# Queries of six head groups as row products of three fp32r terms, turned by transposes

### Which function is being tuned?

```python
h = _layernorm(x) * (1 + ca) + sa                    # x: (4, 256, 512) fp32
q = rms_norm(h @ Wq + bq, gq)                        # Wq, Wk, Wv: (512, 4096)
k = rms_norm(h @ Wk + bk, gk)
v = h @ Wv + bv                                      # 32 heads of 128
attn = softmax(q @ k^T / sqrt(128))                  # per head
x = x + ga * ((attn @ v) @ Wo + bo)
h = _layernorm(x) * (1 + cb) + sb
x = x + gb * (h @ W^T + bias + lora(h))
```

### What does the change do?

Pairs 0, 1, 14 and 15 keep their direct queries. The other twelve pairs form six groups of two pairs (four heads). For a group, ScalarE and VectorE split the query weights into `q_split` (double buffered), TensorE computes the own tokens' rows for all four heads as three fp32r terms over four tiles, 12 matmuls with 512 columns moving, ScalarE copies the bank into `q_rows`, and TensorE turns the four 128x128 blocks with transposes. The gain of those queries moves from VectorE to ScalarE. The order of TensorE changes: keys 2, 3 and 4 follow each other, the rows of a group come behind the keys of its second pair (for the first group behind pair 4), and the transposes behind the next key pair. Three value chunks instead of five are loaded among the keys.

```diff
--- before.py
+++ after.py
...
@@ -35,7 +35,7 @@
 SPLIT = 4
 BANKS = 4
 WV_SLOTS = 8
-EARLY_WV = 5
+EARLY_WV = 3
 WO_RAW = 4
 WO_SPLIT = 2
 V_SPLIT = WV_SLOTS - WO_SPLIT
...
@@ -47,6 +47,9 @@
 HALVED = (0, KT - 1)
 
 WEIGHED = (2, 2, 2, KT - 1)
+
+DIRECT_Q = (0, 1, PAIRS - 2, PAIRS - 1)
+GROUPS = range(1, NG - 1)
 
 SA, CA, GA, SB, CB, GB = range(6)
 LATE = (GA, GB, SB, CB)
...
@@ -85,6 +88,9 @@
 
         kT = sb("kT", [P, H, S])
         qT = sb("qT", [P, H, OWN])
+
+        with nc.sbuf_tensor("q_split", [P, 2, 2, KT, HPG * HD], F32R) as q_split:
+            pass
         v = sb("v", [P, NG, TT, GW])
         w_raw = sb("w_raw", [P, RAW * 2 * KT * HD])
         w_hi = sb("w_hi", [P, SPLIT * 2 * KT * HD], F32R)
...
@@ -157,7 +165,8 @@
 
         bank = [ctx.enter_context(nc.psum_tensor(f"bank{i}", [P, 512], F32)) for i in range(8)]
         xT_bank, shift_bank, scale_bank = bank[2:4], bank[6:8], bank[4:6]
-        k_bank, q_bank = bank[0:BANKS], bank[4:8]
+        k_bank, row_bank, column_bank = bank[0:BANKS], bank[7], bank[5]
+        Q_BANK = {0: bank[4], 1: bank[6], PAIRS - 2: bank[6], PAIRS - 1: bank[4]}
         rms_bank, rk_bank = bank[3], bank[2]
         s_bank, t_bank, o_bank, sum_bank, v_bank = bank[0:2], bank[2:4], bank[4], bank[5], bank[6:8]
         O_BANK = {H - 2: bank[0], H - 1: bank[1]}
...
@@ -212,8 +223,14 @@
             return k_bank[j if n < 2 else (n // 2 + 1) % BANKS][:, j * S:(j + 1) * S]
 
         def q_place(n):
-            j = n % 2
-            return q_bank[j if n < 2 else (n // 2 + 1) % BANKS][:, j * OWN:(j + 1) * OWN]
+            p, j = divmod(n, 2)
+            if p not in DIRECT_Q:
+                return column_bank[:, n % HPG * OWN:(n % HPG + 1) * OWN]
+            return (bank[5] if n == 1 else Q_BANK[p])[:, j * OWN:(j + 1) * OWN]
+
+        def wq_part(p, part):
+            g, j = divmod(p, 2)
+            return q_split[:, g % 2, part, :, j * 2 * HD:(j + 1) * 2 * HD].rearrange("p k (j n) -> p j k n", j=2)
 
         def v_slot(c):
             return c if c < WV_SLOTS else (c - WV_SLOTS) % V_SPLIT
...
@@ -292,7 +309,8 @@
             for n in range(WO_RAW):
                 load_wo(n)
             sp.dma_start(row_bc[:, :, :], rows.rearrange("(o a) d -> o a d", o=1).to_broadcast([P, 2, D])).then_inc(rows_in, 16)
-            sp.wait_ge(q_mm, PAIRS)
+            sp.wait_ge(q_mm, len(DIRECT_Q))
+            sp.wait_ge(wq_lo, 2 * len(GROUPS))
             sp.wait_ge(w_lo_done, H - 2)
             load_mod2(0)
             for c in range(WV_SLOTS, WV_SLOTS + LEAD):
...
@@ -356,7 +374,10 @@
 
             def square_q(p):
 
-                act.wait_ge(q_mm, p + 1)
+                if p in DIRECT_Q:
+                    act.wait_ge(q_mm, DIRECT_Q.index(p) + 1)
+                else:
+                    act.wait_ge(q_turned, p // 2)
                 g = p // 2
                 after(act, q_summed, g - 2)
                 into = squared_q[g % 2] if g else acc_q
...
@@ -386,30 +407,86 @@
             hi_head(3)
             act.wait_ge(small_in, 16)
             def load_queries(p):
-                slot = SLOT["q", p]
-                act.wait_ge(q_mm, p - RAW // 2 + 1)
+                slot, held = SLOT["q", p], p - RAW // 2
+                if held in DIRECT_Q:
+                    act.wait_ge(q_mm, DIRECT_Q.index(held) + 1)
+                else:
+                    act.wait_ge(wq_lo, held - 1)
                 act.dma_start(raw_pair[:, slot], wq[p]).then_inc(raw_in[slot], 16)
 
-            for p in range(1, PAIRS):
-                square_q(p - 1)
-                if p == 1:
-                    square_k(0)
-                if ("k", p + 1) in BY_HEAD:
-                    hi_head(2 * p + 2)
-                    hi_head(2 * p + 3)
-                elif p + 1 < PAIRS:
-                    hi_w(p + 1)
-                if p + 2 < PAIRS:
-                    load_queries(p + 2)
-                if p + 2 == PAIRS:
-                    hi_wv(0)
-                    hi_wv(1)
-                if p + 1 == PAIRS:
-                    hi_wv(2)
-                    hi_wv(3)
-                    hi_wv(4)
-                square_k(p)
+            def hi_q(p):
+                act.wait_ge(raw_in[SLOT["q", p]], LANDED["q", p])
+                after(act, q_rows_mm, p // 2 - 2)
+                nc.scalar.activation(wq_part(p, 0), raw_pair[:, SLOT["q", p]], ACT.Copy).then_inc(wq_hi, 1)
+
+            def copy_rows(g):
+                act.wait_ge(q_rows_mm, g)
+                nc.scalar.activation(q_rows, row_bank[:, :], ACT.Copy).then_inc(q_rows_copied, 1)
+
+            def gain_turned(g):
+                act.wait_ge(gain_ready, 2)
+                for n in range(g * HPG, (g + 1) * HPG):
+                    nc.scalar.activation(qT[:, n], q_place(n), ACT.Identity, scale=gain[:, n:n + 1],
+                                         bias=gain_bias[:, n:n + 1]).then_inc(q_grouped, 1)
+
+            square_q(0)
+            square_k(0)
+            load_queries(3)
+            hi_head(4)
+            hi_head(5)
+            square_k(1)
+            square_q(1)
+            hi_head(6)
+            hi_head(7)
+            load_queries(4)
+            hi_w(4)
+            hi_q(2)
+            square_k(2)
+            hi_q(3)
+            load_queries(5)
+            hi_w(5)
+            square_k(3)
+            load_queries(6)
+            hi_q(4)
+            hi_q(5)
+            square_k(4)
+            copy_rows(1)
+            hi_w(6)
+            load_queries(7)
+            square_k(5)
+            square_q(2)
+            square_q(3)
+            gain_turned(1)
+            hi_w(7)
+            load_queries(8)
+            for g in GROUPS[2:]:
+                a, b = 2 * g, 2 * g + 1
+                copy_rows(g - 1)
+                hi_q(a)
+                hi_w(a + 2)
+                hi_q(b)
+                square_k(a)
+                load_queries(a + 3)
+                square_q(a - 2)
+                square_q(b - 2)
+                gain_turned(g - 1)
+                hi_w(b + 2)
+                if b + 3 < PAIRS:
+                    load_queries(b + 3)
+                square_k(b)
+            copy_rows(NG - 2)
+            hi_wv(0)
+            hi_wv(1)
+            square_k(PAIRS - 2)
+            square_q(PAIRS - 4)
+            square_q(PAIRS - 3)
+            square_q(PAIRS - 2)
+            hi_wv(2)
+            hi_wv(3)
+            hi_wv(4)
+            square_k(PAIRS - 1)
             square_q(PAIRS - 1)
+            gain_turned(NG - 2)
             nc.scalar.activation(table[:, 1:2], ones[:, 0:1], ACT.Abs_reciprocal_sqrt)
             act.wait_ge(rk_var_ready, 1)
             nc.scalar.activation(rk[:, :], rk_var[:, :], ACT.Abs_reciprocal_sqrt).then_inc(rk_root, 1)
...
@@ -574,6 +651,10 @@
                 nc.vector.tensor_tensor(lo_pair[:, p % SPLIT], raw_pair[:, SLOT["k", p]], hi_pair[:, p % SPLIT].bitcast(F32),
                                         ALU.subtract).then_inc(w_lo_done, 2)
 
+            def lo_q(p):
+                dve.wait_ge(wq_hi, p - 1)
+                nc.vector.tensor_tensor(wq_part(p, 1), raw_pair[:, SLOT["q", p]], wq_part(p, 0).bitcast(F32), ALU.subtract).then_inc(wq_lo, 1)
+
             def lo_head(n):
                 p, j = divmod(n, 2)
                 dve.wait_ge(w_hi_done, n - 1)
...
@@ -635,25 +716,51 @@
             lo_head(3)
             dve.wait_ge(small_in, 16)
             nc.vector.tensor_tensor(gain[:, :], vec[:, VEC_GQ, :], vec[:, VEC_GK, :], ALU.mult).then_inc(gain_ready, 1)
+            dve.wait_ge(gain_ready, 1)
+            nc.vector.tensor_tensor(gain_bias[:, :], gain[:, :], vec[:, VEC_BQ, :], ALU.mult).then_inc(gain_ready, 1)
             nc.vector.tensor_scalar(silu[:, 1], silu[:, 2], ROOT_SIGN, None, ALU.mult).then_inc(silu_halved, 1)
             bias_k(0)
             gain_q(0)
             lo_head(4)
             lo_head(5)
             bias_k(1)
-            for p in range(2, PAIRS - 1):
-                gain_q(p - 1)
-                add_k(p - 1)
-                if ("k", p + 1) in BY_HEAD:
-                    lo_head(2 * p + 2)
-                    lo_head(2 * p + 3)
-                else:
-                    lo_w(p + 1)
-                bias_k(p)
-                if p % 2 == 0 and p > 2:
-                    add_q(p // 2 - 1)
+            lo_head(6)
+            lo_head(7)
+            gain_q(1)
+            lo_w(4)
+            bias_k(2)
+            lo_q(2)
+            add_k(1)
+            lo_q(3)
+            bias_k(3)
+            add_k(2)
+            lo_w(5)
+            add_k(3)
+            bias_k(4)
+            lo_q(4)
+            lo_q(5)
+            lo_w(6)
+            bias_k(5)
+            add_k(4)
+            for g in GROUPS[2:]:
+                a, b = 2 * g, 2 * g + 1
+                lo_w(b)
+                add_k(a - 1)
+                if g == 3:
+                    add_q(1)
+                lo_q(a)
+                bias_k(a)
+                lo_q(b)
+                lo_w(a + 2)
```

(57 more changed lines are left out.)

### What did one profiled run look like?

The page is one execution under the profiler, slowest core; times in us unless marked ns, Lnnn a source line. Parts: engine busy times, 40 slices in busy tenths (PEclk is TensorE's granted clock), DMA queues, the critical chain, the costliest instruction groups (busy, mean ns, idle before and its releaser), DMA issues.

```text
span 207.5 us, 4096 instructions; the slowest of 8 cores (206.2 to 207.5 us)
## 1 busy us (share of the span) xinstructions
PE 202.4 (98%) x1334; PEld 182.7 (88%) x1334; DVE 159.7 (77%) x414; ACT 134.1 (65%) x316; POOL 0.9 (0%) x8
## 2 busy tenths in 40 slices
PE   6989999999999999999999999999999999999994
PEld 6989999999999999998788878888888888886974
DVE  1767766868677576999679978889887997886794
ACT  5033555444445455738798889988998899779540
POOL 1000000000000000000000000000000000000000
PEclk9999999999999999999999999999999999999999
DMA  5999898878799999718976799879779732323101
GB/s 113 295 293 324 275 308 247 276 219 219 219 231 348 265 327 260 266 20 285 233 267 170 184 228 360 145 183 317 258 154 267 233 76 80 104 66 101 38 0 51
DMA packets 17588, 43.08 MB, mean 208 GB/s; under 512 B 2208, under 2 KB 2720, under 8 KB 16928
## 3 DMA queue, kind: packets, MB, share of 16 engines
q1 hardware_dynamic: 15552, 36.00, 60.9%
q10 hardware_dynamic: 2016, 6.82, 9.2%
HBM read 42.55 MB, written 0.26 MB: 206 GB/s over the span
## 4 chain that ended last, share of the span: by engine, by line
PE 91%; DMA 5%; SPq 1%; DVE 1%; issue 0%; DVEq 0%
PE bank L950 22%; PE bank L880 21%; PE bank L875 14%; PE bank L994 9%; PE bank L984 7%; PE bank L966 7%; DMA w_raw<-wk 5%; PE bank L974 3%; PE bank L901 2%; PE bank L1019 1%; PE bank L1086 1%; PE bank L1000 1%; PE bank L1036 1%; PE bank L1080 1%; DVE wv_raw L848 0%; PE bank L1090 0%
## 5 line engine op out<-in xcount | busy, mean ns | idle before, releaser
L950 PE MATMUL bank<-w_hi,hcat 128*128 128x512 f32 x128 | 45.5, 437 | 0.0
L880 PE MATMUL bank<-hcat,w_hi 128*128 128x256 f32 x240 | 45.0, 288 | 0.0
L880 PEld LDWEIGHTS bank<-hcat,w_hi 128*128 128x128 f32 x240 | 37.2, 192 | 0.0
L880 PE MATMUL bank<-hcat,w_lo 128*128 128x256 f32 x120 | 34.0, 283 | 0.0
L875 PE MATMUL bank<-h,w_raw 128*128 128x128 f32 x256 | 31.3, 275 | 0.0
L875 PEld LDWEIGHTS bank<-h,w_raw 128*128 128x128 f32 x256 | 30.2, 192 | 0.1
L372 ACT ACTIVATE work<-kT 128x512 f32<-128x512 f32 x15 | 9.5, 631 | 30.3 <-DVE kT L608 30.3
L950 PEld LDWEIGHTS bank<-w_hi,hcat 128*128 128x128 f32 x128 | 24.0, 189 | 4.8 <-DVE v L714 0.4
L950 PE MATMUL bank<-w_lo,hcat 128*128 128x512 f32 x64 | 25.3, 396 | 0.0
L616 DVE TENSOR_SCALAR qT<-bank,vec,gain 128x128 f32<-128x128 f32 x32 | 11.7, 406 | 17.1 <-ACT work L365 15.9
L880 PEld LDWEIGHTS bank<-hcat,w_lo 128*128 128x128 f32 x120 | 23.0, 191 | 0.0
(11 more groups left out here) (146 smaller groups left out, 339.0 us busy)
## 6 DMA issues: line engine op xcount, KB each, us to landing
wv_raw<-wv SPq DMA_DIRECT2D x32, 256.0 KB, 7.1
wo_raw<-wo SPq DMA_DIRECT2D x32, 256.0 KB, 4.0
w_raw<-wq ACTq DMA_DIRECT2D x13, 512.0 KB, 7.4
w_raw<-wk SPq DMA_DIRECT2D x12, 512.0 KB, 6.6
w_raw<-wmod_late SPq DMA_DIRECT2D x4, 1024.0 KB, 8.7
w_raw<-wk SPq DMA_DIRECT2D x8, 256.0 KB, 11.5
w_raw<-wq SPq DMA_DIRECT2D x3, 512.0 KB, 13.1
wv_raw<-wmod_early SPq DMA_DIRECT2D x4, 256.0 KB, 8.9
```

The costliest lines, as they stand in the source:

```text
L880: last = mm(k_place(n), lhs[:, s, n % 2, k, :], hcat[:, k, rhs], start=k == 0 and i == 0, stop=k == KT - 1 and i == 2)
L950: last = mm(v_bank[t][:, :], hcat[:, k, lhs], rhs[:, s], start=k == 0 and i == 0, stop=k == KT - 1 and i == 2)
```

### How fast was the old version?

| what | before |
|---|---|
| time, median of 2 runs | 209.69 us (209.34 to 210.05) |
| profiled execution, its own time | 209.3 us |
| its span on the slowest core (core 0) | 207.5 us |
| PE, DVE, ACT busy | 98%, 77%, 65% |
| PE, DVE, ACT busy in 50 to 60 us (in pairs) | 10.00, 7.41, 5.02 us |
| DMA share and rate there | 0.77, 211 GB/s |
| the same in 70 to 80 us, with value chunks loading | 1.01, 324 GB/s |
| median from issue to landing, query pairs loaded on ACT's queue | 7.4 us |
| ScalarE idle before the root of the key norm, at 93.4 us | 1.74 us |

### Faster or slower?

The edit cost 2.3% of the run time.

| kernel | time, median | ratio to the kernel before, interval |
|---|---|---|
| before | 209.31 us (208.7 to 210.11, 10 runs) | |
| with the change | 213.88 us (213.07 to 215.67, 11 runs) | 1.0234, 1.0197 to 1.0272 |
| with the change, run once more | 213.34 us (before 209.65 us there) | 1.0209, 1.0166 to 1.0252 |

The change makes the kernel slower by 2.3%. Its cores also drift apart: their spans were 206.2 to 207.5 us before and are 208.0 to 212.1 us now. The metric takes the slowest. A median here holds every execution, while a ratio and its interval leave out those in which one die ran at a lower clock or which took over 1.5% more than the kernel's fastest.

The account below looks back on a forecast made before the run. The prediction took TensorE as the bound, busy for 98% of the span where the change acts. From 209.7 us it took off 2.2 us saved and added 0.3 us for gaps: 207.8 us, range 206.8 to 210.0.

Parts of the forecast that it names:

- I allow 0.3 us for gaps: At the start, keys 2 to 4 follow each other and are wanted 2 to 4 us sooner; 0.3 us added.
- The saving on TensorE: Per group, 3.58 us of direct queries become 2.77 us matmuls and 0.44 us transposes, saving 0.37 us, 2.2 us in six.
- the side engines have room: In a group of 8.95 us, ScalarE and VectorE each take 7.5 us; splits end about 1 us before TensorE wants them.
- The stages behind: Behind the groups the stages are PE-bound too, and fewer early value chunks change nothing that TensorE waits for.
- The gains of the last group: The last gains on ScalarE fall into 1.7 us of its idling.
- The rival: Each group waits 0.7 us for low parts, 4.2 us in all, giving 212.0 us; 4% for slower by over 2%.

### Why was the prediction wrong?

The prediction was 207.8 us, from 2.2 us saved on TensorE and 0.3 us allowed for gaps. Measured were 213.88 us, 4.6 us above the kernel before.

**The main cause.** Twelve pairs of queries became six groups of row products, and to make room for them key pairs 2, 3 and 4 now follow one another on TensorE, with splits of query weights put between those of the keys on ScalarE and VectorE. This start-up, between 25 and 56 us, costs more than six groups save. The stage from key pair 1 to the values was 69.9 us on every core, should have become 67.7 us, and was 70.9 to 74.8 us.

- Late loads: 0 to 3.4 us of that loss, by core, are waits for the weights of key pairs 3 and 4, and 0.44 us ahead of the first group's rows goes with them. The weights of key pair 4 land 10.2 us after their issue on the slowest core, and are wanted 3.6 us sooner than before, as the two query pairs of 1.79 us that stood ahead are gone. The kernel before never waited at key pair 4 on any core.
- Order on the side engines: up to 2.8 us are waits behind that, ahead of the transposes of the second group, key pair 7 and the rows of the third group, and more than half of them comes of ScalarE writing the high part of key pair 7 only behind nine squares and gains of earlier pairs. With that one instruction moved ahead they fell from 1.8 to 0.7 us in the mean over the cores.

With the loads of key pairs 3 and 4 cut the kernel was at 1.013 of the time before. With that high part moved ahead it was at 1.016, and with both, and less of query pairs 3 to 5 loaded as well, at 0.998, against 1.021 to 1.023 for the change. None of the single edits brings the time back, but undoing the first group does: with the queries of pairs 2 and 3 direct again and five groups kept, the kernel was at 1.003 (0.998 to 1.008).

**The step that failed: "I allow 0.3 us for gaps" at the start.** It should have been 3.2 to 7.1 us, the stages measured less 67.7 us. The prediction saw the place (keys 2 to 4 are wanted 2 to 4 us sooner) but gave it no time from the rows. They were at hand in the table of transfers of the kernel before (what is loaded, KB each, median us from issue to landing; the eight of 256 KB are key pairs 0 to 3, head by head):

```profile
w_raw<-wk SPq DMA_DIRECT2D x12, 512.0 KB, 6.6
w_raw<-wk SPq DMA_DIRECT2D x8, 256.0 KB, 11.5
```

In this program a key load is issued only when its slot is free, so a pair wanted 4 us sooner has no earlier load to draw on.

**The saving on TensorE was right.** A group was forecast at 8.95 us and repeats every 8.94 us. The transposes take 0.44 us, and from the third group's rows on TensorE does its work without a wait of over 0.2 us. Where all waits were gone, on three cores of the run with the high part moved ahead and the loads cut, the stage was 67.6 us, against the 67.7 us that the forecast saving gives.

**That the side engines have room held in the steady part, with less to spare than forecast.** The prediction put 7.5 us a group on each; they are busy 7.88 and 8.04 of 9.00 us there, and TensorE waits for neither. At the start they are no busier (79% and 76% of 24 to 56 us on core 0), and yet TensorE waits for them, as they stand for loads and for each other: VectorE stood 3.54 us for the one high part. With the squares and sums of five key pairs cut, the waits for the third rows and the second transposes halved. An engine that takes its work in order is held by what stands ahead in its list, and the average over a group doesn't show that.

**The stages behind were put at nothing.** From the values to the end the kernel takes 117.1 to 117.7 us, where it took 116.8 to 116.9 us before. The gains of the last group did fall into idle time of ScalarE, as forecast: it still idles 0.4 us ahead of the root of the key norm. Of the rest 0.3 us is TensorE standing for VectorE's copy of the values. With the first group undone that wait is gone although the last gains are in place; its cause stays open.

**The rival named the right direction for a wrong reason.** It reckoned 0.7 us of waiting in each group, 212.0 us in all. There is no such wait in steady groups; all but 0.3 to 0.9 us of the loss is in the start-up. Nor was the slower outcome as unlikely as the 4% given to it: side engines 88% busy and loads just in time are a condition in which one late piece counts in full.

**Why the slowest core matters.** The wait for a load differs by core and by execution, and the metric takes the worst. With the high part of pair 7 ahead the mean stage fell from 73.0 to 71.1 us, but that of the slowest core only from 74.9 us (core 5) to 74.0 us (core 6), both after long waits for key pair 4, and the time was 213.2 us after 213.3 us.

### What carries over to other kernels?

When a change packs the same consumers closer at the start of a stream, price each load there by its issue (when is the slot free?) and its time to land, against the new time at which it is wanted; the gain per steady group doesn't show this, and here the start alone cost 3.2 to 7.1 us against 2.2 us saved. Where side engines work in order, write down for the first two groups when each piece is wanted by the critical engine, and put the splits for it ahead of squares and gains that nobody waits for. And look at every core: a queue without slack turns a spread of loads that cost nothing into the time of the slowest core.

### What did the runs show of the hardware?

A wait can cost twice. On core 2 of the change's first profile TensorE waited 2.4 us ahead of key pair 4, and the granted clock then fell to 0.50, so that the key pair took 4.63 us instead of 2.87 us. After 3.2 us of waiting, on core 5 in the run made again, it took 5.46 us. On core 6 of the first profile a wait of 2.6 us, behind one of 0.8 us, left the clock at 1.00. The clock's two levels here, 0.50 and 1.00, are 1.2 and 2.4 GHz. The Trainium skill, page "TensorE: Matmul & The Clock Gate", section "Part 1: The HAM clock gate", has the array's clock pass 4 of 8 pulses when TensorE has been idle and 8 of 8 when it has been busy; the traces agree, with 0.50 and 1.00.

The key loads, issued by SyncE, and the query loads, issued by ScalarE, fill the DMA engines together: their share is 1.02 at 320 GB/s on core 0 between 24 and 32 us. The Trainium skill, page "DMA: Bandwidth & Descriptors", section "Issuing engines are not separate DMA queues", says that transfers run on the same 16 engines and interleave, whoever issued them. The trace shows the full share; no run here moved a load from one queue to the other.
